# Indirect transfers in steps of half a batch, paced by the plan's exponentials and gelus, under another order of the steps

**Profile.** The page is one execution under the profiler, slowest core; times in us unless marked ns, Lnnn a source line. Parts: engine busy times, 40 slices in busy tenths (PEclk is TensorE's granted clock), DMA queues, the critical chain, the costliest instruction groups (busy, mean ns, idle before and its releaser), DMA issues.

```text
span 1069.7 us, 23185 instructions
## 1 busy us (share of the span) xinstructions
PE 909.9 (85%) x7486; PEld 763.0 (71%) x7486; DVE 678.7 (63%) x2209; ACT 548.6 (51%) x1320; POOL 442.7 (41%) x688
## 2 busy tenths in 40 slices
PE   5897999498999988989999986889988999989810
PEld 4786888477899967866788865666666788878710
DVE  3565776366654447878752776787776465478853
ACT  1354666244555555666766674566656654434300
POOL 7000100007500066457500286223777157377774
PEclk9798999789999998889999988898998999989965
DMA  4565566837387544254577434332444699897422
GB/s 78 102 109 136 125 127 126 175 68 177 80 183 186 141 77 66 42 114 85 124 201 175 95 59 64 43 37 45 89 92 120 195 276 331 277 295 232 115 60 56
DMA packets 111512, 138.49 MB, mean 129 GB/s; under 512 B 12036, under 2 KB 85794, under 8 KB 111394
## 3 DMA queue, kind: packets, MB, share of 16 engines
q1 hardware_dynamic: 100002, 114.97, 46.7%
q0 software_dynamic: 10240, 20.99, 7.5%
q10 hardware_dynamic: 1152, 1.05, 0.5%
HBM read 70.25 MB, written 42.48 MB: 105 GB/s over the span
## 4 chain that ended last, share of the span: by engine, by line
PE 46%; DMA 19%; POOL 11%; issue 9%; SPq 7%; DVE 6%; ACT 1%; POOLq 0%; DVEq 0%; ACTq 0%
DMA QK<-parts 10%; POOL xs L871 6%; PE bank_O L1126 6%; PE bank_N L1218 4%; PE bank_S L1081 4%; DMA G<-yd,ypos 4%; PE bank_FH L1206 4%; PE bank_T L1104 3%; PE bank_T L1108 3%; PE bank_S L1079 3%; PE bank_S L1077 3%; POOL G L885 3%; SPq L730 3%; PE bank_T L1106 3%; PE bank_N L1134 2%
## 5 line engine op out<-in xcount | busy, mean ns | idle before, releaser
L1292 DVE TENSOR_REDUCE mp<-bank_S 128x3 f32<-128x384 f32 (+1 forms) x512 | 304.1, 619 | 150.7 <-PE bank_S L1081 111.0
L942 ACT ACTIVATE P<-bank_T 128x384 f32<-128x384 f32 (+1 forms) x512 | 259.7, 543 | 88.5 <-PE bank_T L1108 61.2
L885 POOL DMA_INDIRECT G<-yd,ypos x160 | 154.9, 968 | 87.6 <-issue 51.9
L871 POOL DMA_INDIRECT xs<-X,ypos x160 | 155.8, 974 | 48.6 <-issue 44.7
L1126 PE MATMUL bank_O<-P,V 128*32 128x256 f32 (+1 forms) x2048 | 128.9, 371 | 0.5 <-ACT OT L949 0.4
L1077 PE MATMUL bank_S<-QK 96*128 96x256 f32 x512 | 111.5, 321 | 13.6 <-DMA QK<-parts 6.7
L1104 PE MATMUL bank_T<-QK 128*128 128x256 f32 x512 | 111.2, 320 | 6.1 <-ACT P L942 5.5
L1079 PE MATMUL bank_S<-rmat 128*128 128x256 f32 x256 | 93.1, 364 | 22.9 <-DMA QK<-parts 22.0
L1081 PE MATMUL bank_S<-QK 96*128 96x128 f32 (+1 forms) x512 | 105.2, 293 | 0.0
L822 POOL TENSOR_TENSOR rstd<-mv,half 128x2 f32<-128x2 f32 x48 | 9.5, 198 | 227.8 <-DVE mv L1345 227.5
L1077 PEld LDWEIGHTS bank_S<-QK 96*128 96x128 f32 x512 | 79.6, 201 | 31.3 <-DVE mp L1292 20.3
(11 more groups left out here) (171 smaller groups left out, 1705.0 us busy)
## 6 DMA issues: line engine op xcount, KB each, us to landing
QK<-parts SPq DMA_DIRECT2D x192, 128.0 KB
QK<-wtab SPq DMA_DIRECT2D x76, 257.0 KB, 3.8
W<-w_in SPq DMA_DIRECT2D x46, 321.0 KB, 3.5
QK<-xs SPq DMA_DIRECT2D x38, 256.0 KB, 5.0
yd<-P SPq DMA_DIRECT2D x38, 256.0 KB, 4.0
xs<-zeros SPq DMA_DIRECT2D x17, 512.0 KB, 8.3
xp<-xs SPq DMA_DIRECT2D x22, 256.0 KB, 3.9
yd<-yb SPq DMA_DIRECT2D x22, 256.0 KB, 4.1
```

The costliest lines, as they stand in the source:

```text
L871: pool.indirect_dma_start(xs[g % 2], bass.IndirectOffsetOnAxis(ypos[L][:, 2 * b + blk, k:k + 1], 0), X[:, 2 * b + blk, :], None).then_inc( ...
L885: pool.indirect_dma_start(G[i][:, blk, k, :], None, yd[g], bass.IndirectOffsetOnAxis(ypos[L][:, 2 * b + blk, k:k + 1], 0))\
L942: act.activation(P[:, (h // 4) % 2, h % 4, 0:n], bank[("T0", "T1")[h % 2]][:, 0:n], ACT.Exp, scale=SCALE)\
L1292: dve.tensor_reduce(mp[:, a % 2, 0:n, h], bank[("S0", "S1")[h % 2]][:, 0:n * w] .rearrange("p (a c) -> p a c", a=n), AX.X, ALU.max).then_i ...
```

**Old kernel.**

| what | value |
|---|---|
| median of 3 runs | 1070.6 us (1066.03 to 1073.96) |
| the profiled execution's own time | 1071.45 us |
| its span | 1069.7 us |
| granted TensorE clock, mean | 0.925 |
| TensorE busy | 909.9 us, 85% |
| VectorE busy | 678.7 us, 63% |
| ScalarE busy | 548.6 us, 51% |
| GpSimd busy | 442.7 us, 41% |
| chain that ended last | PE 46%, DMA 19%, POOL 11%, issue 9%, SPq 7%, DVE 6% |

**Computes.**

```python
x = _layernorm(x + _L0_attn_ref(x, w_qkv, w_out))            # 16 heads, causal softmax
x = _layernorm(x + _L0_ffn_ref(x, gate_w, gate_b, w1, b1, w2, b2))   # 8 experts, top 2, relu, hidden 256
x = _layernorm(x + _L1_attn_ref(x, w_in, b_in, w_out, b_out))
x = _layernorm(x + _L1_ffn_ref(x, ...))                      # 15 experts, top 3, gelu(g) * h, and a shared expert

# the expert layers, in short
probs = softmax(x @ gate_w + gate_b)
gates, idx = top_k(probs, K)
y = sum over k of gates[k] * expert[idx[k]](x)
```

**Change tried.** Scatter and gather steps lose their index k: one step issues the two (first layer) or three (second layer) transfers of half a batch in a row. Ahead of them GpSimd waits until as many exponentials and gelus have been done as the plan has ahead of the step. The values of `PRM` are others, so the order of all steps is another; durations and dependencies in the plan are the same but for the scatters and gathers.

```diff
-PRM = {"l_stack": 6.92, "l_max": (7.09, 7.63), "l_x": (3.04, 7.9), "l_w": (7.6, 6.44), "l_y": (4.27, 5.12),
-       "period": (49.03, 33.19, 157.48), "first": (26.69, 20.29, 19.87, 157.84), "lag_s": (2.52, 13.18, 55.99, 7.33),
...
+PRM = {"l_stack": 6.18, "l_max": (5.56, 9.37), "l_x": (1.96, 8.67), "l_w": (7.8, 1.0), "l_y": (5.83, 4.7),
+       "period": (39.26, 50.01, 174.33), "first": (11.97, 27.51, 6.8, 100.51), "lag_s": (7.45, 17.14, 45.5, 34.76),
...
-            for j in range(2 * TOPK[L]):
-                add(t + PRM["scat"][0] + PRM["scat"][1] * (TOPK[L] * i + j / 2), "POOL", 1.26, 2.5, "scatter", q0 + i, j // TOPK[L], j % TOPK[L],
+            for blk in range(2):
+                add(t + PRM["scat"][0] + PRM["scat"][1] * TOPK[L] * (i + blk / 2), "POOL", 1.26 * TOPK[L], 2.5, "scatter", q0 + i, blk,
                     after=[("ypos_add", q0 + i), ("normalise", 0, q0 + i), ("clear_xs", filled[-1])] + read)
...
-                for k in range(TOPK[L]):
-                    add(t + gap * k / (2 * TOPK[L]), "POOL", 1.26, 2.4, "gather", q, blk, k,
-                        after=[("page_store", c) for c in first] + [("ypos_add", q), ("combine", q - RC, blk)])
+                add(t, "POOL", 1.26 * TOPK[L], 2.4, "gather", q, blk,
+                    after=[("page_store", c) for c in first] + [("ypos_add", q), ("combine", q - RC, blk)])
...
+def paces():
+
+
+    done = {"exp": 0, "gelu": 0}
+    at = {}
+    for name, x in PLAN:
+        if name in done:
+            done[name] += 1
+        elif name in ("scatter", "gather"):
+            at[(name,) + x] = done["exp"], done["gelu"]
+    return at
+
+
+PACE = paces()
...
+            def keep_pace(*step):
+                exps, gelus = PACE[step]
+                if exps:
+                    pool.wait_ge(exped.sem, exps)
+                if gelus:
+                    pool.wait_ge(gelued.sem, gelus)
+
+            def scatter(a, blk):
...
                 pool.wait_ge(normed[0].sem, normed[0].all(a))
-                pool.indirect_dma_start(xs[g % 2], bass.IndirectOffsetOnAxis(ypos[L][:, 2 * b + blk, k:k + 1], 0),
-                                        X[:, 2 * b + blk, :], None).then_inc(scattered[g].sem, DMA)
+                keep_pace("scatter", a, blk)
+                for k in range(TOPK[L]):
+                    pool.indirect_dma_start(xs[g % 2], bass.IndirectOffsetOnAxis(ypos[L][:, 2 * b + blk, k:k + 1], 0),
+                                            X[:, 2 * b + blk, :], None).then_inc(scattered[g].sem, DMA)
...
                 pool.wait_ge(yplaced.sem, yplaced.all(q))
-                pool.indirect_dma_start(G[i][:, blk, k, :], None, yd[g],
-                                        bass.IndirectOffsetOnAxis(ypos[L][:, 2 * b + blk, k:k + 1], 0))\
-                    .then_inc(gathered[L][i][blk].sem, DMA)
+                keep_pace("gather", q, blk)
+                for k in range(TOPK[L]):
+                    pool.indirect_dma_start(G[i][:, blk, k, :], None, yd[g],
+                                            bass.IndirectOffsetOnAxis(ypos[L][:, 2 * b + blk, k:k + 1], 0))\
+                        .then_inc(gathered[L][i][blk].sem, DMA)
```

More of the change, by code:

```diff
@@ L150, in shared_y_bank @@
     return ("N", "T1")[b % 2]
-PRM = {"l_stack": 6.92, "l_max": (7.09, 7.63), "l_x": (3.04, 7.9), "l_w": (7.6, 6.44), "l_y": (4.27, 5.12),
-       "period": (49.03, 33.19, 157.48), "first": (26.69, 20.29, 19.87, 157.84), "lag_s": (2.52, 13.18, 55.99, 7.33),
-       "step_s": (4.1, 3.52, 0.0, 0.84), "lag_t": (16.89, 20.84, 42.49, 41.25), "step_t": (3.28, 1.62, 2.95, 7.75),
-       "lag_o": (1.45, 6.13, 9.97, 0.0), "v": (392.92, 259.92, 352.93, 107.02), "lag_r": (14.88, 50.7, 40.44, 2.06),
-       "pre": (209.29, 12.28), "pre_w": (59.53, 91.44), "gap": 21.0, "f0": (55.94, 69.0), "f0_step": (0.19, 0.62),
[8 rows of a table removed]
-       "shift": (-44.77, -60.0, -24.47, 46.07, 45.16, 17.24, -14.25, -28.88, -39.89, 39.67, -60.0, -55.45, 33.41, 13.03, -59.66, 51.1, 3.17, -33.13, 13.79, 4.61, -8.21, -8.96, 11.15, 60.0, 3.86, -0.46, -45.17, 49.41, -37.27, -60.0, -34.76, -42.98),
-       "ld": (139.44, 66.35, 233.96, 0.0, 261.09), "clear": (326.65, 165.06), "comb": 397.38}
+PRM = {"l_stack": 6.18, "l_max": (5.56, 9.37), "l_x": (1.96, 8.67), "l_w": (7.8, 1.0), "l_y": (5.83, 4.7),
+       "period": (39.26, 50.01, 174.33), "first": (11.97, 27.51, 6.8, 100.51), "lag_s": (7.45, 17.14, 45.5, 34.76),
+       "step_s": (3.21, 1.96, 1.35, 0.4), "lag_t": (16.9, 24.72, 14.47, 47.48), "step_t": (2.18, 0.81, 2.29, 0.42),
+       "lag_o": (4.38, 6.11, 4.15, 31.32), "v": (333.14, 93.89, 400.0, 360.19), "lag_r": (10.98, 39.38, 38.1, 2.76),
+       "pre": (213.64, 109.0), "pre_w": (99.05, 71.39), "gap": 11.72, "f0": (30.45, 0.0), "f0_step": (3.9, 0.0),
[8 rows of a table added]
+       "shift": (-10.79, -13.13, -55.05, 7.21, 60.0, 33.76, -58.69, -31.27, -12.13, 55.61, -54.51, -41.56, 60.0, 5.47, -10.57, 28.51, 1.76, -4.17, 20.22, 13.7, -16.35, 3.74, 4.44, 21.9, -60.0, -31.41, -32.77, 60.0, -44.51, -56.26, -56.92, -39.53),
+       "ld": (276.7, 145.73, 343.57, 55.93, 270.55), "clear": (45.06, 175.72), "comb": 399.87}
 def plan():
@@ L264, in chunk @@
         C0 = (0, C1_FROM)[L]
-        add(t - PRM["pre"][L], "SP", 0.48, PRM["l_x"][L], "x_load", c, after=[("scatter", q, 1, TOPK[q // NB] - 1) for q in range(2 * NB) if group_of(q) == g]
+        add(t - PRM["pre"][L], "SP", 0.48, PRM["l_x"][L], "x_load", c, after=[("scatter", q, 1) for q in range(2 * NB) if group_of(q) == g]
             + [("page_T", n) for n in chunk_pages(c - rx)[-1:] if c >= C0 + rx] + ([("scores_T", NA - 2, 15)] if L else []))
@@ L294, in shared @@
         add(t + 4.2, "DVE", 0.44, 0.1, "shared_add", b,
-            after=[("shared_fc2", b)] + [("scatter", q, 1, TOPK[q // NB] - 1) for q in range(2 * NB) if group_of(q) == group_of(NB + b)],
+            after=[("shared_fc2", b)] + [("scatter", q, 1) for q in range(2 * NB) if group_of(q) == group_of(NB + b)],
             frees=shared_y_bank(b))
@@ L317, in group @@
                 t = due_combine + gap * (i + blk / 2)
-                for k in range(TOPK[L]):
-                    add(t + gap * k / (2 * TOPK[L]), "POOL", 1.26, 2.4, "gather", q, blk, k,
-                        after=[("page_store", c) for c in first] + [("ypos_add", q), ("combine", q - RC, blk)])
+                add(t, "POOL", 1.26 * TOPK[L], 2.4, "gather", q, blk,
+                    after=[("page_store", c) for c in first] + [("ypos_add", q), ("combine", q - RC, blk)])
                 add(t + PRM["comb"], "DVE", (0.6, 0.88)[L], 0.1, "combine", q, blk,
-                    after=[("gather", q, blk, TOPK[L] - 1), ("route_weight", q)] + ([("shared_add", q - NB)] if L else []))
+                    after=[("gather", q, blk), ("route_weight", q)] + ([("shared_add", q - NB)] if L else []))
             norm(1, q, due_combine + gap * (i + 0.5) + PRM["comb"] + 1.5, [("combine", q, 0), ("combine", q, 1)])
@@ L860, in ypos_mul @@
                     .then_inc(shifted.sem, 1)
-            def scatter(a, blk, k):
+            def keep_pace(*step):
[5 more added lines that the diff above has]
+            def scatter(a, blk):
                 L, b = a // NB, a % NB
                 g = group_of(a)
-                if b == GROUP[g][1] and blk == 0 and k == 0:
+                if b == GROUP[g][1] and blk == 0:
                     pool.wait_ge(xs_clear[g].sem, xs_filled(g) * DMA)
@@ L870, in scatter, with gather @@
                 pool.wait_ge(normed[0].sem, normed[0].all(a))
-                pool.indirect_dma_start(xs[g % 2], bass.IndirectOffsetOnAxis(ypos[L][:, 2 * b + blk, k:k + 1], 0),
-                                        X[:, 2 * b + blk, :], None).then_inc(scattered[g].sem, DMA)
-            def gather(q, blk, k):
+                keep_pace("scatter", a, blk)
+                for k in range(TOPK[L]):
+                    pool.indirect_dma_start(xs[g % 2], bass.IndirectOffsetOnAxis(ypos[L][:, 2 * b + blk, k:k + 1], 0),
+                                            X[:, 2 * b + blk, :], None).then_inc(scattered[g].sem, DMA)
+            def gather(q, blk):
                 L, b = q // NB, q % NB
                 g = group_of(q)
-                if b == GROUP[g][1] and blk == 0 and k == 0:
+                if b == GROUP[g][1] and blk == 0:
                     wait_stored(pool, g)
```

**Estimate beforehand.** TensorE was taken as close to the limit in the attention and page stages, GpSimd's indirect transfers as what runs in the tail. Sum: 1070.6 - 13 (order) + 3 (larger steps), about 1060 us; range 1038 to 1086.

**Outcome.** The edit cost 2.1% of the run time.

The kernel got slower: 1091.97 us in the median against 1069.15 us before, both over ten runs of one comparison. The ratio is 1.0212, with a 95% interval of 1.0188 to 1.0237. One disturbed execution of the changed kernel, at 2891.28 us, is outside that ratio; its other runs there lie between 1087.34 and 1094.68 us. The profiled execution took 1085.53 us, with a span of 1083.7 us, so the trace shows some 14 us of a loss that is nearer 23 us.

What follows compares the result with a forecast made beforehand.

Steps and rivals of the forecast that it cites:

- The waits cost nothing where the plan is true.: Ahead of GpSimd's transfers: waits on the plan's counts hold transfers until ScalarE reaches the same place; no time charged.
- The opposite case: GpSimd's only queue: blocked transfers also block inverse deviations and routes, 2 us per eighth step, about 1088 us; slower chance 0.24.
- They keep the transfers from crowding the stacks.: The waits hold transfers back from TensorE's stacked operands, for which it waited 22.0 us before; no separate gain credited.
- The new order was credited with 13 us: Attention and page stages: a better order returns half of 26 us, 14 us TensorE idle plus roughly 12 us lower clock.
- one poor stretch: 600 to 700 us: TensorE busy 82.42 us at clock 0.88, against 96.53 us at 1.00 between 500 and 600 us.
- The larger steps were charged 3 us: GpSimd: a step of three holds it about 3.7 us instead of 1.25, delaying later results; mostly slack, 3 us charged.
- The tail was left as it is: From 1000 us to the end GpSimd's gathers run; none is removed or shortened, so these 70 us stay unchanged.

**Why the prediction was wrong.**

The prediction was that the kernel would get faster, to 1060 us, within 1038 to 1086 us; it measured 1091.97 us against 1069.15 us, a ratio of 1.0212 (1.0188 to 1.0237), so it went the other way and beyond the range.

The main cause of the loss is the waits that the change puts ahead of the indirect transfers, for the exponentials and gelus that the plan has there: they block GpSimd's only queue. With these waits left out, and the new order and the larger steps kept, the kernel took 1071.04 us, level with the kernel before (ratio 1.0010, 0.9975 to 1.0045). With every wait kept but asking for 8 exponentials and 2 gelus fewer, it took 1071.57 us. So it is neither the instruction nor the tie to ScalarE, but the time for which GpSimd stands. The profile of the changed kernel has 39.8 us of such waits, and that of the looser waits 6.1 us, no piece longer than the 0.3 us between any two transfers. With those gaps taken off, by the idle time before gathers and scatters (102.9 and 55.3 us with the waits, 79.9 and 48.5 us without), the waits added 29.8 us.

How that reaches the end can be followed in the traces in part. The plan is laid out from estimated durations, and on the chip ScalarE is at times some exponentials or gelus short of the place that the plan has ahead of a transfer: a wait for it ended last ahead of 28 of the 128 steps, after 8.5 us at the longest. The wait then holds the transfers and everything behind them. One such place in the timeline of the changed kernel's GpSimd, with six gathers (three steps of two) between two inverse deviations, which are the 1/sqrt(variance) of a layer norm (rstd):

```profile
388.94 0.21 POOL L837 TENSOR_TENSOR rstd<-mv,half 128x2 f32<-128x2 f32 x1
...
395.13 0.94 POOL L911 DMA_INDIRECT G<-yd,ypos  x1 [1.98 <-ACT P L968]
...
398.44 0.94 POOL L911 DMA_INDIRECT G<-yd,ypos  x1 [1.12 <-ACT P L968]
...
400.65 0.21 POOL L837 TENSOR_TENSOR rstd<-mv,half 128x2 f32<-128x2 f32 x1
```

and the same steps with the waits left out:

```profile
389.59 0.19 POOL L837 TENSOR_TENSOR rstd<-mv,half 128x2 f32<-128x2 f32 x1
...
393.75 0.94 POOL L909 DMA_INDIRECT G<-yd,ypos  x1 [0.30 <-DVE X L1535]
...
396.25 0.96 POOL L909 DMA_INDIRECT G<-yd,ypos  x1 [0.30 <-issue]
...
398.49 0.20 POOL L837 TENSOR_TENSOR rstd<-mv,half 128x2 f32<-128x2 f32 x1
```

The lines shown are the first gathers of the second and third step. From the first inverse deviation to the second it is 11.7 us with the waits and 8.9 us without. Other steps behind such gathers are route differences and positions, on which the routing waits. The Trainium skill, in "TensorE: Matmul & The Clock Gate", section "Architectural detail: the array is 16× 32×32, not 1× 128×128", calls GpSimd's queue a strict FIFO for each of the engine's Q7 cores (its own processors). The trace agrees: in the 1.98 and 1.12 us before the two held gathers, GpSimd ran none of the steps behind them. What waits for GpSimd's results grew with it. The changed kernel:

```profile
DVE X L1537 <- DMA G<-yd,ypos: 49.5, 24, 7.9
...
ACT X L1003 <- POOL rstd L842: 18.2, 17, 2.6
```

and without the waits:

```profile
DVE X L1535 <- DMA G<-yd,ypos: 36.6, 15, 7.7
...
ACT X L1001 <- POOL rstd L842: 13.7, 17, 1.6
```

VectorE stands 12.9 us longer for gathered rows and ScalarE 4.5 us longer for an inverse deviation. The looser waits have 37.1 and 11.3 us in these rows, though their profiled execution took 1079.03 us, so these rows don't just follow the length of the execution.

The delay arrives in two parts. One is ahead of the tail: TensorE, fed by both, starts its last product with V at 844.9 us in the changed kernel and at 834.6 us without the waits, and the first gather of the second layer starts at 940.24 us and 928.72 us. One execution of each can't show this, since the profiled one with the looser waits, with nothing blocked, has 843.3 and 937.92 us. Where the waits fit worse it is clear: in the old order with the larger steps the waits moved the last product from 844.8 to 873.7 us and that gather from 936.50 to 967.09 us. The other part is in the tail, in which GpSimd issues the 96 gathers of the second layer and some of them are held for a gelu. From the first of them to the end of the span it is 139.2 us without the waits and 139.3 us with the looser ones, but 143.5 us in the changed kernel, 148.0 us with the waits ahead of gathers alone, and 162.7 against 140.2 us in the old order with the larger steps. The waits of gathers for a gelu in these three kernels are 3.0, 7.5 and 16.0 us.

Roughly two thirds of the idle time that the waits add arrive at the end: 21 of 29.8 us here (15.8 us by the spans of the two profiled executions), and 52.7 of 71.9 us in the old order with the larger steps, where the waits raised the idle time before gathers from 86.5 to 130.6 us, that before scatters from 50.2 to 78.0 us, and the time from 1077.0 to 1129.7 us.

Point by point:

- **"The waits cost nothing where the plan is true."** This is the step that failed. The sum had no term for them, on the silent assumption that the chip keeps the plan's time to within a step. They added 29.8 us of idle time before transfers, and their price was 21 us. The opposite case, blocked transfers holding the steps behind them for a time of about 1088 us, was described, with 0.24 as the chance of any loss over 1%; it is what happened. Of the 39.8 us of waits, 28.4 us stand before gathers between 300 and 720 us, and keeping the waits ahead of gathers alone gave 1086.0 us. The figure of that case was not added up right: 2 us at every eighth of 128 steps is 32 us, which on the forecast of 1060 us makes about 1092 us and not 1088. That 1092 us is the measured time is luck, since it holds a gain of 13 us that did not come and a loss of 32 us where 21 us were measured.
- **"They keep the transfers from crowding the stacks."** Little of it is seen. TensorE's wait for stacked operands, the lines of both layers together, was 28.7 us before (22.0 + 6.7), 32.6 us with the waits (22.3 + 10.3) and 34.4 us with the waits left out (23.5 + 10.9), 1.8 us less with them than without.
- **The new order was credited with 13 us,** half of what one poor stretch was short of a good one. Together with the larger steps it brought nothing measurable: without the waits, 1071.04 us. If the larger steps cost as much here as in the old order, 6.3 us, the order returned about that, and not 13 us. From 600 to 700 us TensorE is busy for 81.74 us, and was for 82.42 us before. That a stretch has idle time did not say that this order would fill it.
- **The larger steps were charged 3 us.** In the old order, alone, they cost 6.3 us (ratio 1.0059, 1.0027 to 1.0090): right in kind, half the size. In the new order they can't be told from the order, and the two together cost nothing.
- **The tail was left as it is.** Nearly right: from the first gather of the second layer to the end of the span it is 140.1 us before and 143.5 us after, with 3.0 us of waits for a gelu in it; without the waits it is 139.2 us.
- **The new values without the new step size** give 1154.96 us, 82 us over the kernel before. The forecast spoke of a better order as if it were a property of the values; the order comes of values and step sizes together.

Two things stay open. Why about two thirds of GpSimd's lost time arrive was not isolated; that ScalarE is itself held up by results of GpSimd, so that a wait for ScalarE lengthens the next one, is argued from the traces and not shown. And no run parts the delay of the held transfers themselves, which VectorE feels, from that of the steps behind them in the queue: in all of them both come together.

**What to carry to other kernels.**

A semaphore wait that no data need turns a plan's estimate into a bound: it can only hold back, and it also holds whatever stands behind it in the same queue, so charge it for the time in which the chip differs from the plan. If pacing is wanted, leave slack of the size of that difference (here 8 exponentials and 2 gelus made the cost vanish), and look in the list of waits for rows whose releaser gives the waiter no data. Values tuned for a list scheduler hold for one set of step sizes; test a new set of values with the steps and without the new waits, before crediting it with anything.

**What the runs showed of the hardware.**

A wait whose count has been reached costs next to nothing on GpSimd: with the loosened waits in place the kernel took 1071.57 us, without them 1071.04 us, and the gap between two transfers stays at 0.30 us.

An indirect transfer of this kernel holds GpSimd for 0.94 us (gather) or 0.96 us (scatter) at the median, whichever kernel it is in and whether it is issued alone or as one of three; the median from there to landing is 2.6 us for gathers in the changed kernel. The Trainium skill, in "Perfetto Trace Analysis", section "DMA Instruction — SWDGE (GPSIMD)", says that the profiled end of such an instruction is the end of writing its descriptors and not the end of the movement. The trace agrees, with 0.94 us against 2.6 us.

The order of the engines' queues alone is worth more here than the waits or the larger steps: with single transfers in both and the values of the plan alone changed, the same instructions took 1.0763 times as long (1.0709 to 1.0817), with the granted TensorE clock at 0.893 in place of 0.925.
